# A recommender tower on one core: four of the seven pair products as three single-pass matmuls over a rounded part and a rest

## The chip, the cores and the metric

The kernel runs on one core of a Trainium2 chip. The metric is the device time of one launch in microseconds (us). The time before is 670.05 us, the median of three runs (666.95 to 670.15).

## The reference, cut to what matters

For 512 samples, 39 embedding rows of 16 numbers are gathered from 39 tables. Three cross layers follow, and their sums over the embedding dimension go through a small MLP (400 to 512 to 256 to 1).

```
e = stack([tbl_i[ids[:, i]] for i in range(39)], axis=1)     # 512 x 39 x 16
x0 = xk = e
for W in (f0, f1, f2):                                       # 128 outputs each
    z  = einsum('bfd,bgd->bfgd', x0, xk).reshape(b, f*g, d)
    xk = einsum('bpd,pm->bmd', z, W)
    outs.append(xk)
result = concatenate(outs, axis=1).sum(-1)                   # 512 x 384
h = relu(concatenate([result, dense_ctx], 1) @ W_top1 + b_top1)
y = relu(h @ W_top2 + b_top2) @ W_top3
```

The change is about the first layer, whose inner product is over pairs of x0 with itself. The kernel uses the symmetry of the pairs: it forms the products of each field with the field `s` places further on, for 20 shifts.

## The kernel before, in words

Eight samples of 16 dimensions make a tile of 128 columns. Three tiles make a step of 384 columns, so there are 64 tiles and 22 steps (s = 0 to 21), the last with one tile. Steps 0 and 1 and the last ones are written out and the others loop.

**The first layer** of a step is done one step ahead, in the step before. SyncE brings the gathered rows through a scratch tensor in HBM into `x0_rep` and `x0_shifted`. VectorE multiplies the two, chunk by chunk (`multiply_pairs`, L540), into one of three buffers of `pairs`, 117x384 in f32. There are seven chunks. TensorE sums them into one PSUM tile (`sum_pairs`, L686) with one f32 matmul each; the profile shows such a matmul as two records, named `x_ps`. ScalarE then rounds the sum to `x1_hi` (L434, the type fp32r) and VectorE makes the rest `x1_lo` (L547).

**The second layer** of a step is 30 positions, called `at`: three tiles (t) of ten chunks (c), at = 10t + c. At each position TensorE makes one chunk of `y` with three single-pass fp32r matmuls (L698, L699, L700): high part by high weights, high part by low weights, low part by high weights. Its output goes to one of five PSUM banks in turn. Chunk 9 is 384 columns wide, the others 512. What takes a chunk up is fixed by c:

- c = 2, 5, 8: VectorE, four multiply-adds out of PSUM (L577)
- c = 0, 1: ScalarE, four multiplications straight into the accumulators (L461)
- c = 3, 6, 9: ScalarE multiplies into `prod` (L461), VectorE adds it (L584)
- c = 4, 7: ScalarE multiplies into `prod` (L461), GpSimd adds it (L379)

After a tile VectorE merges the two accumulators (L591), folds them in the next tile at c = 2 (L597) and c = 3 (L604), and TensorE's `make_s` (L708) follows at c = 8.

**The order on each engine** is written out by hand and every engine runs strictly in that order. The lists `AT_MULTIPLY` and `AT_SUM` say behind which position VectorE multiplies a pair chunk and behind which TensorE sums it. GpSimd has four slots per step in which it starts gathers for later steps (L369), each just ahead of one of its adds; a slot can also copy a row of indices first (L357):

```
for t in range(tiles_of(s)):
    for i, c in enumerate(c for c in range(Y_CHUNKS) if KIND[c] == ADD_G):
        if i < 2:
            at = t * 2 + i
            ... take_rows / gather of GATHERS_AT[at] ...
        add(s, par, t, c)
```

With two such chunks in a tile, the slots stand ahead of the adds of positions 4, 7, 14, 17, 24 and 27.

After the last step comes the third layer (39 groups of three fp32r matmuls, L770 to L772) and the MLP.

Of the kernel before, what the change touches and what calls it, by code (L numbers as in the profile page):

```python
# [32 lines left out]
BATCH, FIELDS, DIM, CROSS, CONTEXT = 512, 39, 16, 128, 16  # L33
HIDDEN1, HIDDEN2 = 512, 256
P = 128
# [43 lines left out]


AT_ROWS = 2
AT_MULTIPLY = [2, 3, 5, 8, 11, 14, 17]
AT_SUM = [7, 10, 13, 16, 19, 22, 25]
AT_R0 = 29


# [7 lines left out]
def program(nc, ids, offsets, table, identity, w0_upper, w0_lower, w1, w2, dense, wt1,  # L94
# [4 lines left out]
    with ctx:  # L99
        def sb(name, shape, dtype):  # L100
            return ctx.enter_context(nc.sbuf_tensor(name, shape, dtype))
# [4 lines left out]
        def sem(name):  # L106
            return ctx.enter_context(nc.semaphore(name))
# [5 lines left out]
        identity_sb = sb("identity_sb", [GF, GF], f32)  # L113
        w0 = sb("w0", [GF, PAIR_CHUNKS * CROSS], f32)
        pairs = sb("pairs", [GF, PAIR_BUFS, GROUPS * P], f32)
        w1_hi = sb("w1_hi", [P, FIELDS * CROSS], f32r)
        with ExitStack() as until_layer_2:
            w1_lo = until_layer_2.enter_context(
# [76 lines left out]
        g_op = sem("g_op")  # L195
        ones_set = sem("ones_set")
        w0_ready = sem("w0_ready")
        w1_hi_ready = sem("w1_hi_ready")
        w1_lo_ready = sem("w1_lo_ready")
        transposed = sem("transposed")  # L200
# [26 lines left out]
        def pair_rows(c):  # L227

            return GF

        def wait(engine, semaphore, value):

# [118 lines left out]
        @block.gpsimd  # L351
        def _(gp):
            def take_rows(s, par, pair):

                wait(gp, gather_done[par], pair * SPT * 16)
                gp.sem_inc(waits_over, 1)
                nc.gpsimd.tensor_copy(rows_now[:, par, :],  # L357
                                      rows_sb[:, bass.ds(s * SPT, SPT)]).then_inc(rows_taken, 1)

            def gather(s, par, pair, which):  # L360

                gp.wait_ge(rows_taken, s + 1)


                wait(gp, transposed, s - 1)
                wait(gp, scratch_written[par], pair * 2 * 16)
                gp.sem_inc(waits_over, 1)
                for r in which:
                    nc.gpsimd.indirect_dma_start(  # L369
                        out=gathered[:, par, r * DIM:(r + 1) * DIM], out_offset=None, in_=table,  # L370
                        in_offset=bass.IndirectOffsetOnAxis(ap=rows_now[:, par, r:r + 1], axis=0),
                    ).then_inc(gather_done[par], 16)

            def add(s, par, t, c):
                n, tp = s * GROUPS + t, (par * GROUPS + t) % 2
                width = chunk_fields(c) * CROSS
                gp.wait_ge(prod_ready, n * PRODUCTS + PRODUCTS_TO[c])
                wait(gp, g_op, n * G_OPS + G_OPS_TO[c] - 1)
                nc.gpsimd.tensor_tensor(acc_g[:, tp, 0:width], acc_g[:, tp, 0:width],  # L379
                                        prod[:, SLOT[c], 0:width], ALU.add).then_inc(g_op, 1)  # L380

            def step(s, par, pair):


# [4 lines that stand above are left out]
                            if GATHERS_AT[at][0] >= GATHERS_BEGUN:  # L389
                                if has(s, 2):  # L390
                                    gather(s + 2, par, pair + 1, GATHERS_AT[at])
                            elif has(s, 3):
                                if GATHERS_AT[at][0] == 0:
                                    take_rows(s + 3, 1 - par, pair + 1 + par)
                                gather(s + 3, 1 - par, pair + 1 + par, GATHERS_AT[at])
                        add(s, par, t, c)

            gp.wait_ge(ids_loaded, 32)
            nc.gpsimd.tensor_tensor(rows_sb[:, :], ids_sb[:, :],
                                    offsets_sb[:, :].to_broadcast([GF, STEPS * SPT]),  # L400
                                    ALU.add).then_inc(rows_known, 1)
            gp.wait_ge(rows_known, 1)
            take_rows(0, 0, 0)
            gather(0, 0, 0, range(SPT))
            take_rows(1, 1, 0)
            gather(1, 1, 0, range(SPT))
            take_rows(2, 0, 1)
            gather(2, 0, 1, range(GATHERS_BEGUN))
            run_steps(gp, step, 2)


            for i in range(FIELDS // W2_FIELDS):
                cols = slice(i * W2_FIELDS * CROSS, (i + 1) * W2_FIELDS * CROSS)
                gp.wait_ge(w2_hi_ready, i + 1)
                nc.gpsimd.tensor_tensor(
                    w2_lo[:, cols], w2_raw[:, cols],
                    w2_hi[:, cols], ALU.subtract).then_inc(w2_lo_ready, 1)

        @block.scalar
        def _(act):  # L420
# [10 lines left out]
            def round_x1(s, par):  # L431
                width = tiles_of(s) * P
                act.wait_ge(pairs_used, (s + 1) * PAIR_CHUNKS)
                nc.scalar.activation(x1_hi[:, par, 0:width], x1_ps[:, 0:width],  # L434
                                     ACT.Copy).then_inc(x1_hi_ready, 1)
# [54 lines left out]
                                     ACT.Copy).then_inc(w1_hi_ready, 1)  # L490
            act.wait_ge(ones_set, 1)
            copy_rows(0, 0, 0)
            round_x1(0, 0)
            run_steps(act, step)

# [31 lines left out]
        def _(dve):  # L527
            def multiply_pairs(s, par, c):
                width, rows, buf = tiles_of(s) * P, pair_rows(c), c % PAIR_BUFS
                if isinstance(s, int) and s == 0 and c < FIRST_CHUNKS:  # L530
                    dve.wait_ge(x0_first_loaded, 2 * 16)
                else:
                    dve.wait_ge(x0_loaded, loads_to(s))
                if c >= PAIR_BUFS:
                    dve.wait_ge(pairs_used, s * PAIR_CHUNKS + c - PAIR_BUFS + 1)
                else:
                    wait(dve, pairs_used, (s - 1) * PAIR_CHUNKS + max(
                        i for i in range(PAIR_CHUNKS) if i % PAIR_BUFS == c) + 1)
                begin = c * GROUPS * P
                nc.vector.tensor_tensor(pairs[0:rows, buf, 0:width], x0_rep[0:rows, 0:width],  # L540
                                        x0_shifted[0:rows, begin:begin + width],
                                        ALU.mult).then_inc(pairs_ready, 1)

            def rest_of_x1(s, par):
                width = tiles_of(s) * P
# [61 lines left out]
            def step(s, par, pair):  # L607
                dve.wait_ge(rows_copied, s + 1)
                for t in range(tiles_of(s)):
                    for c in range(Y_CHUNKS):  # L610
                        at = t * Y_CHUNKS + c
                        if KIND[c] in (MULT_V, ADD_V):
                            accumulate(s, par, t, c)

                        n, before = s * GROUPS + t, (par * GROUPS + t + 1) % 2
                        if c == AT_FOLD and (t or not isinstance(s, int) or s):
                            fold(n - 1, before)
                        if c == AT_X2 and (t or not isinstance(s, int) or s):
                            make_x2(n - 1, before)
                        if has(s, 1):  # L620
                            if at in AT_MULTIPLY:
                                multiply_pairs(s + 1, 1 - par, AT_MULTIPLY.index(at))
                            if at == AT_SUM[-1]:
                                rest_of_x1(s + 1, 1 - par)
                            if at == AT_R0:
                                sum_x1(s + 1, 1 - par)
                    merge(n, (par * GROUPS + t) % 2)
# [11 lines left out]
                                        ALU.subtract).then_inc(w1_lo_ready, 1)  # L639
            for c in range(PAIR_CHUNKS):  # L640
                multiply_pairs(0, 0, c)
            rest_of_x1(0, 0)
            sum_x1(0, 0)
            run_steps(dve, step)
# [24 lines left out]
        def _(pe):  # L669
# [8 lines left out]
            def sum_pairs(s, par, c):  # L678
                width, rows, i = tiles_of(s) * P, pair_rows(c), s * PAIR_CHUNKS + c
                if c == 0:  # L680
                    wait(pe, r0_ready, s)
                out, buf = x1_ps[:, 0:width], c % PAIR_BUFS
                w = slice(c * CROSS, (c + 1) * CROSS)
                first, final = c == 0, c == PAIR_CHUNKS - 1
                pe.wait_ge(pairs_ready, i + 1)
                mm(out, w0[0:rows, w], pairs[0:rows, buf, 0:width], start=first,  # L686
                   stop=final).then_inc(pairs_used, 1)

            def y_chunk(s, par, t, c):
                n, width = s * GROUPS + t, chunk_fields(c) * CROSS  # L690
# [160 lines left out]
```

## Time and profile before

| | |
|---|---|
| median of 3 runs | 670.05 us (666.95 to 670.15) |
| the profiled execution: time, span | 671.02 us, 669.0 us |
| TensorE busy | 95% of the span |
| VectorE busy | 83% |
| ScalarE busy | 82% |
| GpSimd busy | 57% |
| mean granted TensorE clock | 0.992 of full speed |

A busy share counts the time in which an instruction of the engine is on record. A TensorE record lasts longer than the spacing between two matmuls, as they are pipelined; the spacing of starts, and the chain, tell what a matmul costs. A record of VectorE or GpSimd can include time in which the instruction was held up. Line numbers are those of the kernel before.

### The profile page before, as it was taken

To read this page: it belongs to the slowest core of one execution; us is meant where nothing else is said; L and a number is where in the kernel's file an instruction comes from. 1 tells how busy PE (TensorE), PEld (TensorE's weight loads), DVE (VectorE), ACT (ScalarE), POOL (GpSimd) and SP (SyncE) were. 2 spreads that over 40 slices of the span, in tenths; PEclk is the share of its full clock that TensorE was granted. 3 is DMA by queue.
4 is the path that set the end of the run, shared out by engine and by line. 5 is a ranking of instruction groups with operands and counts; after the bars stand their busy time and mean duration, and the time that the engine had idled before them with its cause. 6 is when DMAs were issued, how large, how long until landed. Compare 5 with 4: busy or idle time off the path is not lost.

```text
span 669.0 us, 13133 instructions
## 1 busy us (share of the span) xinstructions
PE 635.7 (95%) x2599; PEld 480.3 (72%) x2599; DVE 556.6 (83%) x1400; ACT 545.4 (82%) x1895; POOL 383.3 (57%) x344
## 2 busy tenths in 40 slices
PE   0589999999999999999999999999999999999998
PEld 0557777777777777777777777777777777785663
DVE  4139989889889898898998988988989889887892
ACT  3047988989989889899898898998998989997671
POOL 6744665655656666556667565565666655234420
PEclk9989999999999999999999999999999999999999
DMA  6452031230230312302212113033021120203000
GB/s 214 96 178 89 19 95 28 75 98 11 89 89 14 94 29 71 96 11 89 68 36 93 35 66 96 11 89 91 15 91 42 59 96 11 87 4 154 0 1 0
DMA packets 29576, 44.03 MB, mean 66 GB/s; under 512 B 16701, under 2 KB 25574, under 8 KB 26971
## 3 DMA queue, kind: packets, MB, share of 16 engines
q1 hardware_dynamic: 23924, 42.46, 19.6%
q0 software_dynamic: 5632, 1.35, 2.7%
q8 instruction: 7, 0.11, 0.1%
q14 instruction: 13, 0.11, 0.0%
HBM read 40.42 MB, written 2.00 MB: 63 GB/s over the span
## 4 chain that ended last, share of the span: by engine, by line
PE 89%; DVE 4%; DMA 3%; POOL 1%; issue 1%; SPq 0%; ACT 0%; DVEq 0%; POOLq 0%
PE y_ps L699 21%; PE y_ps L698 21%; PE y_ps L700 21%; PE x_ps L686 14%; PE s_ps L708 5%; DVE s_lo L651 3%; DMA x_shifted<-x_scratch 2%; POOL gathered L369 1%; PE y_ps L782 1%; DMA gathered<-in_table,rows_now 0%; PE y_ps L770 0%; PE y_ps L772 0%; PE y_ps L771 0%; PE y_ps L748 0%; DVE acc_v L584 0%
## 5 line engine op out<-in xcount | busy, mean ns | idle before, releaser
L461 ACT ACTIVATE prod<-y_ps,x_rows 128x128 f32<-128x128 f32 x1216 | 339.2, 396 | 41.5 <-PE y_ps L700 34.0
L698 PE MATMUL y_ps<-w_hi,x_hi 128*128 128x512 f32 (+1 forms) x640 | 307.9, 481 | 2.5 <-DVE acc_v L577 1.3
L379 POOL TENSOR_TENSOR acc_g<-acc_g,prod 128x512 f32<-128x512 f32 x128 | 172.7, 1349 | 181.9 <-ACT prod L461 180.5
L699 PE MATMUL y_ps<-w_lo,x_hi 128*128 128x512 f32 (+1 forms) x640 | 249.6, 390 | 0.0
L700 PE MATMUL y_ps<-w_hi,x_lo 128*128 128x512 f32 (+1 forms) x640 | 249.1, 389 | 0.0
L369 POOL DMA_INDIRECT gathered<-in_table,rows_now x176 | 189.2, 1075 | 57.7 <-issue 34.6
L577 DVE SCALAR_TENSOR_TENSOR acc_v<-y_ps,x_rows,acc_v 128x128 f32<-128x128 f32 x768 | 215.3, 342 | 4.9 <-PE y_ps L700 2.5
L584 DVE TENSOR_TENSOR acc_v<-acc_v,prod 128x512 f32<-128x512 f32 (+1 forms) x192 | 135.8, 707 | 51.3 <-ACT prod L461 50.7
L698 PEld LDWEIGHTS y_ps<-w_hi,x_hi 128*128 128x128 f32 x640 | 120.3, 188 | 45.6 <-ACT x_hi L434 1.8
L699 PEld LDWEIGHTS y_ps<-w_lo,x_hi 128*128 128x128 f32 x640 | 120.7, 189 | 40.5
L700 PEld LDWEIGHTS y_ps<-w_hi,x_lo 128*128 128x128 f32 x640 | 120.2, 188 | 25.6
L686 PE MATMUL x_ps<-pairs,w 117*128 117x384 f32 (+1 forms) x308 | 123.7, 487 | 6.0 <-DVE pairs L540 6.0
L540 DVE TENSOR_TENSOR pairs<-x_rep,x_shifted 117x384 f32<-117x384 f32 (+1 forms) x154 | 92.7, 603 | 19.7 <-DMA x_shifted<-x_scratch 17.5
L461 ACT ACTIVATE acc_v<-y_ps,x_rows 128x128 f32<-128x128 f32 x256 | 73.6, 382 | 10.9 <-PE y_ps L700 10.8
L461 ACT ACTIVATE acc_g<-y_ps,x_rows 128x128 f32<-128x128 f32 x256 | 74.5, 397 | 0.8 <-PE y_ps L700 0.2
L686 PEld LDWEIGHTS x_ps<-pairs,w 117*128 117x128 f32 x308 | 59.2, 194 | 20.5 <-issue 9.2
L591 DVE TENSOR_TENSOR acc_v<-acc_v,acc_g 128x512 f32<-128x512 f32 x64 | 44.0, 687 | 4.9
L708 PE MATMUL s_ps<-x_diag,x 128*128 128x320 f32 x128 | 45.0, 433 | 0.0
L440 ACT ACTIVATE S<-s_ps 128x320 f32 (+1 forms) x64 | 29.2, 456 | 13.2 <-PE s_ps L708 11.0
L651 DVE TENSOR_TENSOR s_lo<-S,s_hi 128x512 fp32r<-128x512 f32 x39 | 33.3, 924 | 6.6 <-ACT s_hi L511 6.6
L511 ACT ACTIVATE s_hi<-S 128x512 fp32r<-128x512 f32 x39 | 23.8, 626 | 7.8 <-PE y_ps L772 6.7
L708 PEld LDWEIGHTS s_ps<-x_diag,x 128*128 128x128 f32 x128 | 24.1, 189 | 6.6 <-issue 0.8
(66 smaller groups left out, 265.8 us busy)
## 6 DMA issues: line engine op xcount, KB each, us to landing
x_shifted<-x_scratch SPq DMA_DIRECT2D x21, 1228.5 KB
x_rep<-x_scratch SPq DMA_DIRECT2D x22, 175.5 KB
gathered<-in_table,rows_now POOLq DMA_INDIRECT x176, 2.6
x_diag<-x_rows SPq DMA_DIRECT2D x176, 7.5 KB
S<-in_w SPq DMA_DIRECT2D x3, 832.0 KB, 8.5
w_raw<-in_w SPq DMA_DIRECT2D x1, 1344.0 KB, 7.5
x_scratch<-gathered SPq DMA_DIRECT2D x22, 58.5 KB
wt_sb<-in_wt SPq DMA_DIRECT2D x1, 768.0 KB, 4.6
```

What stands on the lines that cost most here:

```text
L369: nc.gpsimd.indirect_dma_start(out=gathered[:, par, r * DIM:(r + 1) * DIM], out_offset=None, in_=table, in_offset=bass.IndirectOffsetOnAxi ...
L379: nc.gpsimd.tensor_tensor(acc_g[:, tp, 0:width], acc_g[:, tp, 0:width], prod[:, SLOT[c], 0:width], ALU.add).then_inc(g_op, 1)
L461: last = nc.scalar.activation(into[:, i * CROSS:(i + 1) * CROSS], y_bank(c)[:, i * CROSS:(i + 1) * CROSS], ACT.Copy, scale=x0_rows[:, par, ...
L540: nc.vector.tensor_tensor(pairs[0:rows, buf, 0:width], x0_rep[0:rows, 0:width], x0_shifted[0:rows, begin:begin + width], ALU.mult).then_in ...
L577: nc.vector.scalar_tensor_tensor(lane, y_bank(c)[:, i * CROSS:(i + 1) * CROSS], x0_rows[:, par, t, f:f + 1], lane, ALU.mult, ALU.add).then ...
L584: nc.vector.tensor_tensor(acc_v[:, tp, lanes], acc_v[:, tp, lanes], prod[:, SLOT[c], lanes], ALU.add).then_inc(v_op, 1)
L651: nc.vector.tensor_tensor(s_lo[:, f, :], S[:, f, :], s_hi[:, f % S_BUFS, :], ALU.subtract).then_inc(s_lo_ready, 1)
L686: mm(out, w0[0:rows, w], pairs[0:rows, buf, 0:width], start=first, stop=final).then_inc(pairs_used, 1)
L698: mm(y, hi, w1_hi[:, w], start=True, stop=False)
L699: mm(y, hi, w1_lo[:, w], start=False, stop=False)
L700: mm(y, lo, w1_hi[:, w], start=False, stop=True).then_inc(y_for_vector if KIND[c] == MULT_V else y_for_scalar, 1)
L708: mm(s_ps[:, 0:SPT * FCOLS], x2[:, tp, :], x0_diag[:, par, t, :], start=True, stop=True).then_inc(s_made, 1)
```

## The change

Chunks 0 to 3 of the pairs are no longer one f32 matmul each, for all steps but the first. GpSimd copies the chunk into a tile of type fp32r (`round_pairs`), which rounds it; VectorE subtracts that from the chunk (`rest_of_pairs`); TensorE makes three fp32r matmuls of the two parts and the two parts of the weights. The weights are split once, ahead of the first step, by ScalarE and VectorE. Each part has two buffers. The positions of the pair work move, and a buffer of `pairs` is free when the rest is made and no longer when the matmul is done.

```diff
-AT_MULTIPLY = [2, 3, 5, 8, 11, 14, 17]
-AT_SUM = [7, 10, 13, 16, 19, 22, 25]
+SPLIT_CHUNKS = 4
+SPLIT_BUFS = 2
+AT_MULTIPLY = [1, 2, 5, 8, 13, 16, 19]
+AT_REST = [5, 8, 12, 15]
+AT_SUM = [7, 11, 14, 17, 19, 22, 25]
+ROUND_AT = [(0,), (1,), (2,), (3,), (), ()]
...
+        def splits_to(s, c):
+            return (s - 1) * SPLIT_CHUNKS + c + 1
...
+            def round_pairs(s, c):                                  # GpSimd
+                width = tiles_of(s) * P
+                gp.wait_ge(pairs_ready, s * PAIR_CHUNKS + c + 1)
+                gp.sem_inc(waits_over, 1)
+                if c >= SPLIT_BUFS:
+                    gp.wait_ge(pairs_used, s * PAIR_CHUNKS + c - SPLIT_BUFS + 1)
+                else:
+                    gp.wait_ge(pairs_used, s * PAIR_CHUNKS)
+                gp.sem_inc(waits_over, 1)
+                nc.gpsimd.tensor_copy(pairs_hi[:, c % SPLIT_BUFS, 0:width],
+                                      pairs[:, c % PAIR_BUFS, 0:width]).then_inc(pairs_hi_ready, 1)
...
                                 gather(s + 3, 1 - par, pair + 1 + par, GATHERS_AT[at])
+                            if has(s, 1):
+                                for chunk in ROUND_AT[at]:
+                                    round_pairs(s + 1, chunk)
                         add(s, par, t, c)
...
+            act.wait_ge(w0_ready, 1)                                # ScalarE, once
+            nc.scalar.activation(w0_hi[:, :], w0[:, 0:SPLIT_CHUNKS * CROSS],
+                                 ACT.Copy).then_inc(w0_hi_ready, 1)
...
                 if c >= PAIR_BUFS:                                  # VectorE, multiply_pairs
-                    dve.wait_ge(pairs_used, s * PAIR_CHUNKS + c - PAIR_BUFS + 1)
+                    if c - PAIR_BUFS < SPLIT_CHUNKS and not (isinstance(s, int) and s == 0):
+                        dve.wait_ge(pairs_lo_ready, splits_to(s, c - PAIR_BUFS))
+                    else:
+                        dve.wait_ge(pairs_used, s * PAIR_CHUNKS + c - PAIR_BUFS + 1)
...
+            def rest_of_pairs(s, c):                                # VectorE
+                width = tiles_of(s) * P
+                dve.wait_ge(pairs_hi_ready, splits_to(s, c))
+                if c >= SPLIT_BUFS:
+                    dve.wait_ge(pairs_used, s * PAIR_CHUNKS + c - SPLIT_BUFS + 1)
+                else:
+                    dve.wait_ge(pairs_used, s * PAIR_CHUNKS)
+                nc.vector.tensor_tensor(pairs_lo[:, c % SPLIT_BUFS, 0:width],
+                                        pairs[:, c % PAIR_BUFS, 0:width],
+                                        pairs_hi[:, c % SPLIT_BUFS, 0:width],
+                                        ALU.subtract).then_inc(pairs_lo_ready, 1)
...
                         if has(s, 1):
+                            if at in AT_REST:
+                                rest_of_pairs(s + 1, AT_REST.index(at))
                             if at in AT_MULTIPLY:
                                 multiply_pairs(s + 1, 1 - par, AT_MULTIPLY.index(at))
...
+            dve.wait_ge(w0_hi_ready, 1)                             # VectorE, once
+            nc.vector.tensor_tensor(w0_lo[:, :], w0[:, 0:SPLIT_CHUNKS * CROSS], w0_hi[:, :],
+                                    ALU.subtract).then_inc(w0_lo_ready, 1)
...
-                pe.wait_ge(pairs_ready, i + 1)                      # TensorE, sum_pairs
-                mm(out, w0[0:rows, w], pairs[0:rows, buf, 0:width], start=first,
-                   stop=final).then_inc(pairs_used, 1)
+                if c < SPLIT_CHUNKS and not (isinstance(s, int) and s == 0):
+                    pe.wait_ge(pairs_lo_ready, splits_to(s, c))
+                    if isinstance(s, int) and s == 1:
+                        pe.wait_ge(w0_lo_ready, 1)
+                    hi = pairs_hi[0:rows, c % SPLIT_BUFS, 0:width]
+                    lo = pairs_lo[0:rows, c % SPLIT_BUFS, 0:width]
+                    mm(out, w0_hi[0:rows, w], hi, start=first, stop=False)
+                    mm(out, w0_lo[0:rows, w], hi, start=False, stop=False)
+                    mm(out, w0_hi[0:rows, w], lo, start=False, stop=final).then_inc(pairs_used, 1)
+                else:
+                    pe.wait_ge(pairs_ready, i + 1)
+                    mm(out, w0[0:rows, w], pairs[0:rows, buf, 0:width], start=first,
+                       stop=final).then_inc(pairs_used, 1)
```

## Rows read from the trace of the kernel before

**Rows 1.** The page: busy times, and the chain that ended last.

```profile
PE 635.7 (95%) x2599; PEld 480.3 (72%) x2599; DVE 556.6 (83%) x1400; ACT 545.4 (82%) x1895; POOL 383.3 (57%) x344
...
PE y_ps L699 21%; PE y_ps L698 21%; PE y_ps L700 21%; PE x_ps L686 14%; PE s_ps L708 5%; DVE s_lo L651 3%; DMA x_shifted<-x_scratch 2%; POOL gathered L369 1%; PE y_ps L782 1%; DMA gathered<-in_table,rows_now 0%; PE y_ps L770 0%; PE y_ps L772 0%; PE y_ps L771 0%; PE y_ps L748 0%; DVE acc_v L584 0%
```

**Rows 2.** Busy time by stretch: stretch, its length, then each engine (instructions).

```profile
419.00:526.00 107.00, 107.00 (x446) 82.79 (x445) 95.08 (x253) 95.70 (x347) 66.70 (x61) 1.00 0.22 62
```

**Rows 3.** The chain in order of time, 360 to 395 us: start, length, what.

```profile
369.40 0.23 PE y_ps L700
369.63 0.65 PE x_ps L686 x2
```

**Rows 4.** Timeline of TensorE around a 384-wide chunk: start, record length, what.

```profile
310.00 0.34 PE L699 MATMUL y_ps<-w_lo,x_hi 128*128 128x384 f32 x1
310.18 0.34 PE L700 MATMUL y_ps<-w_hi,x_lo 128*128 128x384 f32 x1
```

**Rows 5.** Timeline of TensorE, one step: the two transposes; first, fourth and sixth sum.

```profile
339.15 0.26 PE L675 MATMUL rows_ps<-identity_sb,gathered 117*128 117x117 f32 x1
...
365.84 0.26 PE L675 MATMUL rows_ps<-identity_sb,gathered 117*128 117x117 f32 x1
369.47 0.81 PE L686 MATMUL x_ps<-pairs,w 117*128 117x384 f32 x2
...
378.04 0.81 PE L686 MATMUL x_ps<-pairs,w 117*128 117x384 f32 x2
...
383.88 0.81 PE L686 MATMUL x_ps<-pairs,w 117*128 117x384 f32 x2
```

**Rows 6.** Timeline of VectorE, same step, from position 29 of the step before to 5.

```profile
365.03 0.57 DVE L584 TENSOR_TENSOR acc_v<-acc_v,prod 128x384 f32<-128x384 f32 x1 [0.36 <-ACT prod L461]
...
366.59 1.11 DVE L577 SCALAR_TENSOR_TENSOR acc_v<-y_ps,x_rows,acc_v 128x128 f32<-128x128 f32 x4
367.63 0.41 DVE L597 TENSOR_TENSOR acc_v<-acc_v 128x256 f32<-128x256 f32 x1
367.96 0.55 DVE L540 TENSOR_TENSOR pairs<-x_rep,x_shifted 117x384 f32<-117x384 f32 x1
368.43 0.68 DVE L584 TENSOR_TENSOR acc_v<-acc_v,prod 128x512 f32<-128x512 f32 x1
...
369.70 1.12 DVE L577 SCALAR_TENSOR_TENSOR acc_v<-y_ps,x_rows,acc_v 128x128 f32<-128x128 f32 x4
370.74 0.60 DVE L540 TENSOR_TENSOR pairs<-x_rep,x_shifted 117x384 f32<-117x384 f32 x1
```

**Rows 7.** Timeline of VectorE, same step, positions 19 and 22.

```profile
382.42 0.97 DVE L584 TENSOR_TENSOR acc_v<-acc_v,prod 128x384 f32<-128x384 f32 x1 [0.65 <-ACT prod L461]
...
384.18 1.12 DVE L577 SCALAR_TENSOR_TENSOR acc_v<-y_ps,x_rows,acc_v 128x128 f32<-128x128 f32 x4
```

**Rows 8.** Timeline of VectorE where the first pair chunk for step 1 is multiplied.

```profile
47.33 0.56 DVE L540 TENSOR_TENSOR pairs<-x_rep,x_shifted 117x384 f32<-117x384 f32 x1 [3.74 <-DMA x_shifted<-x_scratch]
```

**Rows 9.** Timeline of TensorE where that chunk is summed.

```profile
48.03 0.88 PE L686 MATMUL x_ps<-pairs,w 117*128 117x384 f32 x2 [2.06 <-DVE pairs L540]
```

**Rows 10.** Timeline of GpSimd, same step, positions 14 to 17.

```profile
378.24 1.27 POOL L379 TENSOR_TENSOR acc_g<-acc_g,prod 128x512 f32<-128x512 f32 x1 [3.39 <-ACT prod L461]
379.46 0.18 POOL L357 COPY rows_now<-rows_sb 117x8 int32 x1
380.62 1.02 POOL L369 DMA_INDIRECT gathered<-in_table,rows_now  x1 [0.98 <-POOL rows_now L357]
381.68 1.29 POOL L379 TENSOR_TENSOR acc_g<-acc_g,prod 128x512 f32<-128x512 f32 x1
```

**Rows 11.** Timeline of ScalarE, same step: positions 14, then 23 and 24 together.

```profile
376.92 1.15 ACT L461 ACTIVATE prod<-y_ps,x_rows 128x128 f32<-128x128 f32 x4 [0.20 <-PE y_ps L700]
...
385.51 2.18 ACT L461 ACTIVATE prod<-y_ps,x_rows 128x128 f32<-128x128 f32 x8 [0.65 <-PE y_ps L700]
```

**Rows 12.** Timeline of GpSimd at 625 us, in the third layer.

```profile
627.34 1.04 POOL L415 TENSOR_TENSOR w_lo<-w_raw,w_hi 128x384 fp32r<-128x384 f32 x1 [0.98 <-ACT w_hi L501]
```

More of the change, by code:

```diff
@@ L115, in program @@
         pairs = sb("pairs", [GF, PAIR_BUFS, GROUPS * P], f32)
+        w0_hi = sb("w0_hi", [GF, SPLIT_CHUNKS * CROSS], f32r)
+        w0_lo = sb("w0_lo", [GF, SPLIT_CHUNKS * CROSS], f32r)
+        pairs_hi = sb("pairs_hi", [GF, SPLIT_BUFS, GROUPS * P], f32r)
+        pairs_lo = sb("pairs_lo", [GF, SPLIT_BUFS, GROUPS * P], f32r)
         w1_hi = sb("w1_hi", [P, FIELDS * CROSS], f32r)
@@ L197, in program @@
         w0_ready = sem("w0_ready")
+        w0_hi_ready, w0_lo_ready = sem("w0_hi_ready"), sem("w0_lo_ready")
+        pairs_hi_ready, pairs_lo_ready = sem("pairs_hi_ready"), sem("pairs_lo_ready")
         w1_hi_ready = sem("w1_hi_ready")
```

## The prediction

> **What bounds the kernel now.** I read the page first, for the chain that ended last: TensorE holds 89% of it, and the pair products (L686) 14% [rows 1]. The table of stretches then shows that this is no average over different stages: from 419 to 526 us TensorE is on record all 107 us, VectorE 95.1, ScalarE 95.7, GpSimd 66.7 [rows 2], and the two other thirds of the loop read alike. So the loop runs at TensorE's pace, with the two others 11% below it. A step lasts 365.84 - 339.15 = 26.7 us [rows 5], and VectorE has some 3 us of it free.
>
> The chain in order of time gives the spacings: 0.23 us for one single-pass matmul of 512 columns, so 0.70 for a position, and 0.65 for one f32 pair product of 384 columns [rows 3]. At 384 columns a single-pass matmul starts 0.175 us after the one ahead (310.00 to 310.18, one of three such starts that lie 0.17 to 0.18 apart) [rows 4].
>
> I call S0 to S6 the sums of a step, M0 to M6 its multiplications, and for the split chunks H0 to H3 GpSimd's rounding and R0 to R3 VectorE's rest. y5 is TensorE's chunk at position 5, and so on.
>
> **What the change gives.** Three matmuls of 384 columns take 3 x 0.175 = 0.525 us instead of 0.65. That is 0.125 for a chunk and 0.50 for a step, or 10 us over the 20 steps that prepare a full-width one. The Trainium skill, TensorE: Matmul & The Clock Gate, section Back-to-back issue gap, puts a warm single pass at N/2.4 + 2.5 ns, 0.1625 us here, which would make it 13 us; rows 4 decide. The splitting of the weights, one instruction of ScalarE and one of VectorE, comes once, ahead of step 0, where both wait for the first pair sum: I take 0, and its bound is about 1 us (two instructions of 512 columns, at 0.7 us or less like L584 [rows 6]).
>
> **What it adds to engines.** VectorE gets four subtractions of the shape of M, 0.47 us from start to start (367.96 to 368.43) [rows 6], 1.9 us a step. That fits into its 3 us if only the shares count. They don't, since each engine goes strictly in its order: TensorE stops at S0 until R0 is made. So I lay the new order over one traced step.
>
> **S0.** TensorE comes to it at 369.47 [rows 5]. R0 stands behind VectorE's multiply-adds of position 5. Those start at 369.70 and the next instruction at 370.74 [rows 6]. M0 and M1 stand ahead of them before and after the change, so moving M0 in front of position 2 changes nothing there. The lateness is not a backlog that a slower TensorE would work off: it comes from the last add of the step before (365.03, which waited for ScalarE) and the unbroken run behind it, and it restarts in each step. After R0 starts at 370.74, TensorE can start 0.70 us later (the pair chunk at 47.33 was summed from 48.03) [rows 8, 9], at 371.44. TensorE stands still for 1.97 us. H0 runs at about the time of the fold and M1 and may hold them; between 0 and 0.5, I take 0.25.
>
> **S1.** R1 starts 0.53 + 0.70 (y8) + 0.30 + 1.04 = 2.57 us after S0's start, and S1 may start at 3.27. The 0.30 is from the end of a y to VectorE's start on it (383.88 to 384.18) [rows 5, 7], the 1.04 the four multiply-adds [rows 6]. TensorE has S0, y8, make_s (5% of the chain over 64 tiles: 0.52 [rows 1]), y9, y10 and y11 to do, 3.7 us. No stall, with 0.4 to spare.
>
> **S2.** It stands behind y14, and R2 behind position 12 and a fold. From the end of y12: 0.30, the multiply-adds 1.04, the fold 0.33 [rows 6], then 0.70, makes 2.37. TensorE is there after two chunks, 1.40. Stall 0.97.
>
> **S3.** H3 stands in the fourth of GpSimd's slots, behind the add of position 14, an index copy and a gather. From the end of y14: ScalarE multiplies positions 13 and 14 back to back, 2.18 for both [rows 11], from 0.27 after y13, which ended 0.70 earlier: 1.75. GpSimd's add starts 0.17 later [rows 10, 11]; then 1.22 to the copy, 1.16 to the gather, 1.02 + 0.04 to what comes next [rows 10]: 5.36. H3 itself is not in the trace. The nearest rows are the copy of 8 columns, 0.18 [rows 10], and a two-input subtraction of 384 columns, 1.04 [rows 12]; with one input instead of two I take the middle, 0.5, and keep both ends. H3 ends at 5.86.
>
> Who is next matters. GpSimd's add of position 17 has been ready by then and starts about 0.04 later; R3 must first see the semaphore. The trace shows that such a pair excludes each other: VectorE's add at 382.42 lasts 0.97 and ends at 383.39, 0.42 behind the end of GpSimd's add (381.68 + 1.29 = 382.97) [rows 7, 10], where the same shape takes 0.57 elsewhere [rows 6]. So R3 waits: 5.90 + 1.29 + 0.42 = 7.61, and TensorE starts 0.14 later (47.33 + 0.56 to 48.03) [rows 8, 9], at 7.75. It was there at 0.97 + 0.53 + 3 x 0.70 = 3.60. Stall 4.15. The Trainium skill, SBUF — State Buffer, section Who interferes with whom, has the same as a rule: a VectorE instruction with two SBUF inputs and a GpSimd one that reads SBUF hold each other out for a whole instruction, the first to issue wins. The trace agrees, by the 0.42 above. By that rule the sum hangs on who issues first; R3 first is rival 1.
>
> **Moved or hidden.** M6 goes from position 17 to 19, and SyncE starts the next transfers into `x0_shifted` behind it. Those have been early: in the loop no multiplication waits for them, and with steps some 7 us longer they have more time. 0. What is behind R3 on VectorE (position 16, M5, position 18) is not late next, since TensorE itself stands.
>
> **The sum.** A step: -0.50 + 1.97 + 0.25 + 0.97 + 4.15 = +6.84. It holds for steps 1 to 18: 123.1 us. In step 0, S0 moves from 48.03 to about 51.65 (47.33 + 0.47, then 1.04 + 0.47 + 0.60 + 1.04 up to R0, + 0.70), of which some 1.3 us take the place of a wait of TensorE for a bank that follows it now: +2.3, with the rest about +7. In step 19 GpSimd has no copy and no gather ahead of H3: S3's stall is 1.75 + 0.17 + 1.22 + 0.5 + 0.15 + 0.70 - 3.60 = 0.9, the step +3.6. Step 20 works on 128 columns, where every pair instruction is shorter: about +3. Together +137. The span goes from 669.0 to 806, the profiled execution's own time from 671.0 to 808; the median of the runs is 1 us lower: 807.
>
> **Rivals.** (1) R3 gets in ahead of GpSimd's add of position 17. Then S3 may start at 5.86 + 0.15 + 0.70 = 6.71, the stall is 3.1, a step +5.8, all in all +118: 788. Against it: the 0.04 us in which GpSimd goes on [rows 10]. (2) It is worse than the sum: H takes 1.0 (+0.5 at S3, +0.25 at S0), or the exclusion hits R0 or R1 too, as R1 has 0.4 to spare and GpSimd's add is 1.3 long. +7.6 or more a step: 825 to 840. (3) Milder: a gather or the adds come earlier in the shifted schedule than I laid them, and a stall halves: 700 to 768. (4) The other side: the rests are ready when TensorE comes, and only the 0.50 us a step is left: 660. For it speaks that VectorE has 3 us a step free and needs 1.9. It decides as soon as the stalls are under 0.50 us a step together, and S0's alone is 1.97, read straight from the trace.
>
> **How the numbers follow.** The forecast 0.50, rival 1 0.25, rival 2 0.12, rival 3 0.08, rival 4 0.03, no change 0.02. The forecast's own range is 798 to 822. The range goes down to 770 (rival 1 with H at 0.18 and nothing at S0: -0.50 + 1.97 + 0.97 + 2.8 = 5.2 a step, 94 + 12) and up to 838 (rival 2). 0.5%, 3.4 us, is about what a measurement here tells from no change. Faster 0.03, same 0.02, slower 0.95.
>
> **What would show it.** TensorE is no longer on record all the time: in a step of about 33.5 us it waits in front of the first matmul of S0 (about 2 us), S2 (1) and S3 (4), each released by VectorE's rest, and hardly at S1. VectorE waits for GpSimd's copy ahead of R3, and R3's record ends 0.42 behind the end of a GpSimd add. The copies take 0.2 to 1.0. The three matmuls of a chunk start 0.175 apart. I am wrong if TensorE waits only once a step, or if H3 starts ahead of the gather.

## The result: 42% slower, twice the loss that was forecast

The changed kernel takes 949.56 us (median of 4 runs, 946.25 to 950.02) against 668.84 us (4 runs, 666.95 to 670.15). The ratio is 1.419, with a 95% interval of 1.4136 to 1.4243. Forecast were 807 us and a range of 770 to 838. The sign was right; of 281 us lost, 137 had been accounted for, and no rival came near: the worst one was priced at 825 to 840.

The page of the changed kernel, busy time, then the granted clock in tenths over 40 slices:

```profile
PE 730.0 (77%) x2683; PEld 556.8 (59%) x2683; DVE 659.5 (70%) x1485; ACT 539.3 (57%) x1896; POOL 429.1 (45%) x428
...
PEclk9978888887888888788887888888788888889999
```

No engine is full any more [rows 1]: each has become idle for part of the time. And the clock line holds 7s and 8s through the whole loop; it stood at full speed before, where the mean was 0.992. It is 0.858 now.

Who waited, in total, for the changed kernel (what waited, for whom: us, times, longest):

```profile
PE x_ps L745 <- DVE pairs_lo L588: 180.9, 62, 4.8
```

TensorE waits 62 times for the rests, three times a step, 181 us of the 279 that the span has grown. One step of its timeline (start, record length, what, idle time before):

```profile
411.83 0.26 PE L729 MATMUL rows_ps<-identity_sb,gathered 117*128 117x117 f32 x1
...
415.23 0.39 PE L764 MATMUL y_ps<-w_hi,x_lo 128*128 128x512 f32 x1
420.44 0.69 PE L745 MATMUL x_ps<-pairs_hi,w_hi 117*128 117x384 f32 x1 [4.82 <-DVE pairs_lo L588]
...
426.21 0.34 PE L745 MATMUL x_ps<-pairs_hi,w_hi 117*128 117x384 f32 x1
...
429.72 0.44 PE L745 MATMUL x_ps<-pairs_hi,w_hi 117*128 117x384 f32 x1 [0.71 <-DVE pairs_lo L588]
430.00 0.34 PE L746 MATMUL x_ps<-pairs_hi,w_lo 117*128 117x384 f32 x1
430.18 0.34 PE L747 MATMUL x_ps<-pairs_lo,w_hi 117*128 117x384 f32 x1
...
436.55 0.69 PE L745 MATMUL x_ps<-pairs_hi,w_hi 117*128 117x384 f32 x1 [3.93 <-DVE pairs_lo L588]
...
452.79 0.27 PE L729 MATMUL rows_ps<-identity_sb,gathered 117*128 117x117 f32 x1
```

These answer to [rows 5]. S0 starts at 420.44, 4.98 us after position 7 ended (415.23 + 0.23); S1 waits for nothing; S2 waits 0.9, S3 4.1. The step takes 452.79 - 411.83 = 40.96 us, 14.3 more than before. The three waits make 10.0 of it and the cheaper products give back 0.5. The other 4.8 stand in the clock. Four stretches of that step (length; then busy time of TensorE, its weight loads, VectorE, ScalarE, GpSimd; granted clock, DMA):

```profile
418.00:420.40 2.40, 0.00 (x0) 0.00 (x0) 2.40 (x3) 0.00 (x0) 2.21 (x4) 0.50 0.03 3
420.40:424.80 4.40, 4.36 (x11) 3.68 (x12) 2.68 (x8) 0.44 (x1) 1.36 (x2) 0.51 0.02 2
424.80:434.70 9.90, 7.10 (x31) 5.31 (x30) 6.10 (x16) 7.31 (x27) 2.96 (x4) 1.00 0.08 15
436.50:441.30 4.80, 4.75 (x12) 4.07 (x13) 2.19 (x6) 0.44 (x1) 1.88 (x2) 0.50 0.03 3
```

While TensorE stands at S0 and at S3 its clock falls to 0.5, that is 1.2 GHz (at S0 it is 0.97 from 416 to 418 us and 0.50 from 418.0 to 420.4; at S3 it is 0.61 from 434.5 to 436.5), and it stays there for 4.4 and 4.8 us of work behind the wait. Work at half speed loses half of its time: 2.2 + 2.4 = 4.6 us a step. It shows in the spacing:

```profile
421.99 0.63 PE L763 MATMUL y_ps<-w_lo,x_hi 128*128 128x512 f32 x1
422.42 0.63 PE L764 MATMUL y_ps<-w_hi,x_lo 128*128 128x512 f32 x1
```

0.43 us from start to start, where it was 0.23 [rows 3].

Why S0 waits 5 us and not 2 is on VectorE's timeline. Fold, M1, the add of position 3, second fold, position 5, R0; and further down R3:

```profile
414.10 0.72 DVE L646 TENSOR_TENSOR acc_v<-acc_v 128x256 f32<-128x256 f32 x1
414.74 0.55 DVE L576 TENSOR_TENSOR pairs<-x_rep,x_shifted 117x384 f32<-117x384 f32 x1
415.21 0.68 DVE L633 TENSOR_TENSOR acc_v<-acc_v,prod 128x512 f32<-128x512 f32 x1
415.81 1.35 DVE L653 TENSOR_TENSOR x<-acc_v 128x128 f32<-128x128 f32 x1
417.09 1.12 DVE L626 SCALAR_TENSOR_TENSOR acc_v<-y_ps,x_rows,acc_v 128x128 f32<-128x128 f32 x4
418.12 2.26 DVE L588 TENSOR_TENSOR pairs_lo<-pairs,pairs_hi 117x384 fp32r<-117x384 f32 x1
...
434.97 1.53 DVE L588 TENSOR_TENSOR pairs_lo<-pairs,pairs_hi 117x384 fp32r<-117x384 f32 x1 [2.50 <-POOL pairs_hi L406]
```

GpSimd's timeline beside it (a CAST is the rounding):

```profile
415.36 1.66 POOL L393 TENSOR_TENSOR acc_g<-acc_g,prod 128x512 f32<-128x512 f32 x1 [0.83 <-ACT prod L491]
417.20 1.01 POOL L383 DMA_INDIRECT gathered<-in_table,rows_now  x1 [0.18 <-issue]
418.22 0.51 POOL L406 CAST pairs_hi<-pairs 117x384 fp32r<-117x384 f32 x1
418.69 1.27 POOL L393 TENSOR_TENSOR acc_g<-acc_g,prod 128x512 f32<-128x512 f32 x1
...
434.33 0.51 POOL L406 CAST pairs_hi<-pairs 117x384 fp32r<-117x384 f32 x1
434.81 1.26 POOL L393 TENSOR_TENSOR acc_g<-acc_g,prod 128x512 f32<-128x512 f32 x1
```

The second fold takes 1.35 us instead of 0.28 and ends 0.14 behind GpSimd's add (415.36 + 1.66 = 417.02). R0 takes 2.26 instead of 0.55 and ends 0.42 behind the next add (418.69 + 1.27 = 419.96), as the add at 382.42 did before [rows 7, 10]. R0 was held over two GpSimd instructions, H1 and the add. With the first fold's 0.3 these are 3.1 us.

### The profile page after: what moved, and what is told of

Same layout as the page of the kernel before. It is cut to its first block, busy times and chain, and to the rows that moved or that the text cites. A ratio compares the mean times of both kernels' runs of the same rounds, so it can differ in the third digit from the quotient of the medians.

```text
span 947.9 us, 13862 instructions
## 1 busy us (share of the span) xinstructions
PE 730.0 (77%) x2683; PEld 556.8 (59%) x2683; DVE 659.5 (70%) x1485; ACT 539.3 (57%) x1896; POOL 429.1 (45%) x428
## 3 DMA queue, kind: packets, MB, share of 16 engines
q0 software_dynamic: 5632, 1.35, 1.5%
## 4 chain that ended last, share of the span: by engine, by line
PE 47%; DVE 17%; ACT 16%; issue 14%; POOL 3%; DMA 1%; DVEq 1%; ACTq 0%; SPq 0%; POOLq 0%
ACT prod L491 11%; PE y_ps L762 9%; PE y_ps L763 9%; PE y_ps L764 9%; DVE pairs_lo L588 8%; PE x_ps L750 5%; PE s_ps L772 4%; DVE acc_v L626 4%; PE x_ps L745 4%; DVE s_lo L705 2%; PE x_ps L747 2%; PE x_ps L746 2%; ACT acc_v L491 2%; POOL gathered L383 1%; ACT acc_g L491 1%
## 5 line engine op out<-in xcount | busy, mean ns | idle before, releaser
L763 PE MATMUL y_ps<-w_lo,x_hi 128*128 128x512 f32 (+1 forms) x640 | 265.8, 415 | 0.0
L764 PE MATMUL y_ps<-w_hi,x_lo 128*128 128x512 f32 (+1 forms) x640 | 264.5, 413 | 0.0
L745 PE MATMUL x_ps<-pairs_hi,w_hi 117*128 117x384 f32 (+1 forms) x84 | 44.0, 524 | 184.4 <-DVE pairs_lo L588 180.9
L762 PEld LDWEIGHTS y_ps<-w_hi,x_hi 128*128 128x128 f32 x640 | 136.3, 213 | 43.9 <-issue 13.2
L763 PEld LDWEIGHTS y_ps<-w_lo,x_hi 128*128 128x128 f32 x640 | 133.1, 208 | 34.9 <-issue 8.8
L745 PEld LDWEIGHTS x_ps<-pairs_hi,w_hi 117*128 117x128 f32 x84 | 19.6, 234 | 212.8 <-DVE pairs_lo L588 201.2
L588 DVE TENSOR_TENSOR pairs_lo<-pairs,pairs_hi 117x384 fp32r<-117x384 f32 (+1 forms) x84 | 95.6, 1138 | 48.0 <-POOL pairs_hi L406 48.0
L750 PE MATMUL x_ps<-pairs,w 117*128 117x384 f32 (+1 forms) x140 | 64.9, 559 | 3.4 <-DVE pairs L576 3.4
L772 PE MATMUL s_ps<-x_diag,x 128*128 128x320 f32 x128 | 66.6, 615 | 0.0
L406 POOL CAST pairs_hi<-pairs 117x384 fp32r<-117x384 f32 (+1 forms) x84 | 42.0, 501 | 22.7 <-PE x_ps L747 13.3
```

The source lines that it names most:

```text
L588: nc.vector.tensor_tensor(pairs_lo[:, c % SPLIT_BUFS, 0:width], pairs[:, c % PAIR_BUFS, 0:width], pairs_hi[:, c % SPLIT_BUFS, 0:width], AL ...
L745: mm(out, w0_hi[0:rows, w], hi, start=first, stop=False)
L762: mm(y, hi, w1_hi[:, w], start=True, stop=False)
L763: mm(y, hi, w1_lo[:, w], start=False, stop=False)
L764: mm(y, lo, w1_hi[:, w], start=False, stop=True).then_inc(y_for_vector if KIND[c] == MULT_V else y_for_scalar, 1)
L772: mm(s_ps[:, 0:SPT * FCOLS], x2[:, tp, :], x0_diag[:, par, t, :], start=True, stop=True).then_inc(s_made, 1)
```

## The experiments

The kernels of one group ran on one chip, beside the kernel before. The step lengths in the text are from the profiles.

**1. Keep TensorE busy while it waits.** Matmuls on idle data fill a part of the waits at S0 and S3; their output is not used.

```diff
+FILL = {0: 15, 3: 12}
...
+                    if FILL.get(c):
+                        pe.wait_ge(rows_copied, s + 1)
+                        for _ in range(FILL[c]):
+                            mm(rows_ps[:, :], w1_hi[:, 0:P], w1_hi[:, 0:4 * P], start=True, stop=True)
                     pe.wait_ge(pairs_lo_ready, splits_to(s, c))
```

> The changed kernel, with 15 single-pass matmuls of 512 columns on idle data (3.5 us) ahead of TensorE's wait at the first pair sum of a step, and 12 (2.8 us) ahead of the wait at the fourth; their output is not used. Both stretches lie inside the waits of 4.96 and 4.09 us that the trace after shows. Theory A, the lower clock behind each long wait costs time of its own (4.6 us of the 14.3 a step): the granted clock goes back to 0.97 or more and the time falls by 20 x 4.6 to about 860 us, with the two waits 1.3 to 1.5 us long. Theory B, the low clock costs nothing, since TensorE would wait for VectorE's chain anyway: the clock rises, the time stays at 940 to 955.

Measured: 867.57 us (ratio to before 1.299, 1.285 to 1.313), with 567 matmuls more. Timeline of TensorE:

```profile
371.48 0.26 PE L730 MATMUL rows_ps<-identity_sb,gathered 117*128 117x117 f32 x1
375.11 3.57 PE L744 MATMUL rows_ps<-w_hi 128*128 128x512 f32 x15
380.12 0.45 PE L750 MATMUL x_ps<-pairs_hi,w_hi 117*128 117x384 f32 x1 [1.44 <-DVE pairs_lo L589]
...
383.92 0.34 PE L750 MATMUL x_ps<-pairs_hi,w_hi 117*128 117x384 f32 x1
...
390.16 2.89 PE L744 MATMUL rows_ps<-w_hi 128*128 128x512 f32 x12
394.27 0.45 PE L750 MATMUL x_ps<-pairs_hi,w_hi 117*128 117x384 f32 x1 [1.22 <-DVE pairs_lo L589]
...
408.06 0.26 PE L730 MATMUL rows_ps<-identity_sb,gathered 117*128 117x117 f32 x1
```

And the loop from 205 to 526 us:

```profile
205.00:526.00 321.00, 292.40 (x1253) 229.79 (x1252) 256.19 (x589) 206.22 (x757) 171.45 (x170) 1.00 0.15 46
```

The clock stays at full speed and 82 us come back, 4.1 a step in the mean and 4.4 in this one (36.58 us). The wait in front of S0 is as long as it was: S0 starts 8.64 us after the step's transpose, 8.61 in the changed kernel. What is shorter is the work behind the waits: 3.80 us from S0 to S1 instead of 5.77, and 13.79 from S3 to the next transpose instead of 16.24. Theory A holds: the low clock costs what the table of stretches says.

**2. Round on ScalarE.** The same four roundings, at the positions shown.

```diff
-ROUND_AT = [(0,), (1,), (2,), (3,), (), ()]
+ROUND_AT = [3, 6, 10, 13]
...
+                nc.scalar.activation(pairs_hi[:, c % SPLIT_BUFS, 0:width],
+                                     pairs[:, c % PAIR_BUFS, 0:width],
+                                     ACT.Copy).then_inc(pairs_hi_ready, 1)
...
```

> The changed kernel with the four roundings of a step on ScalarE (behind positions 3, 6, 10 and 13) instead of GpSimd. Theory A, two of three waits are made by GpSimd: by its order (a gather and an index copy ahead of the fourth rounding) and by the exclusion of its instructions and VectorE's two-input ones: the wait at the first sum falls from 4.96 to 2 to 3 us, at the third it stays at 0.9, at the fourth it falls from 4.1 to 0.6, no wait is long enough for the clock to fall, a step takes 30 to 31 us and the kernel 735 to 765. Theory B, the waits come from VectorE's load and order alone: the first wait stays above 4 us and the time above 850.

Measured: 753.25 us (1.128, 1.118 to 1.138). TensorE's waits, and R0 on VectorE's timeline:

```profile
PE x_ps L755 <- DVE pairs_lo L598: 59.7, 63, 2.3
```

```profile
417.82 0.69 DVE L598 TENSOR_TENSOR pairs_lo<-pairs,pairs_hi 117x384 fp32r<-117x384 f32 x1
```

Waits of 181 us become 60. In the step at 413 us S0 waits 1.87, S2 0.71 and S3 0.37: at S0 and S2 about the values that the bare order of VectorE gives. Theory A holds for the waits and the time, but not for the clock, which it had left untouched. Behind the wait of 1.87 us TensorE runs for a while at the lower clock (length, engines, clock, as above), and the mean over the kernel is 0.977:

```profile
420.00:425.00 5.00, 5.00 (x19) 4.06 (x18) 3.09 (x8) 2.61 (x9) 1.72 (x2) 0.75 0.07 8
```

**3. All the work, but no wait for the rest.** TensorE sums plain products; GpSimd rounds and VectorE subtracts for nobody. A buffer of `pairs` is again free when its matmul is done, as in the kernel before. The positions stay those of the change.

```diff
-                    if c - PAIR_BUFS < SPLIT_CHUNKS and not (isinstance(s, int) and s == 0):
-                        dve.wait_ge(pairs_lo_ready, splits_to(s, c - PAIR_BUFS))
-                    else:
-                        dve.wait_ge(pairs_used, s * PAIR_CHUNKS + c - PAIR_BUFS + 1)
+                    dve.wait_ge(pairs_used, s * PAIR_CHUNKS + c - PAIR_BUFS + 1)
...
-                if c < SPLIT_CHUNKS and not (isinstance(s, int) and s == 0):
+                if False:
                     pe.wait_ge(pairs_lo_ready, splits_to(s, c))
```

> The changed kernel, but TensorE sums all seven chunks with the plain f32 product, as before, and waits for the multiplication alone; GpSimd still rounds and VectorE still makes the rests, which nobody reads. Theory A, the wait for the rest does the harm and not the added load: 672 to 690 us. Theory B, VectorE with 1.9 us more a step and its exclusion with GpSimd is the bound: 28 us or more a step, over 700 us.

Measured: 745.14 us (1.116, 1.094 to 1.137), 78 us or 3.9 a step more than before. I had expected under 690, and theory B's over 700 is what came. The loop, with VectorE on record 294.6 of 321 us:

```profile
205.00:526.00 321.00, 299.69 (x1176) 216.58 (x1175) 294.56 (x710) 249.77 (x910) 216.95 (x203) 0.99 0.17 52
```

TensorE waits for no rest, but for what stands behind the rests on VectorE: 25.9 us in total for multiplications (6.0 before) and 19.5 for PSUM banks that VectorE empties late (1.3 before). VectorE itself stands 29 us in total for GpSimd's rounding. In the step at 329 us its R3 waits 2.79 for H3 and is then held; M5 comes behind it (350.79), and TensorE stands for M5 at S5:

```profile
348.64 1.63 DVE L585 TENSOR_TENSOR pairs_lo<-pairs,pairs_hi 117x384 fp32r<-117x384 f32 x1 [2.79 <-POOL pairs_hi L406]
```

```profile
351.39 0.91 PE L747 MATMUL x_ps<-pairs,w 117*128 117x384 f32 x2 [2.29 <-DVE pairs L573]
```

So over 75 us come without any wait for a rest: from the added work, the exclusions, GpSimd's late fourth rounding and the moved positions together. No run has the moved positions alone.

**4. Rounding ahead of the gathers.**

```diff
                             at = t * 2 + i
+                            if has(s, 1):
+                                for chunk in ROUND_AT[at]:
+                                    round_pairs(s + 1, chunk)
                             if GATHERS_AT[at][0] >= GATHERS_BEGUN:
...
```

> The changed kernel with each rounding ahead of the index copy and gathers of its slot instead of behind them. Theory A, GpSimd's order makes the fourth wait: it falls from 4.1 to 1 us or less, and with it the second stretch of low clock (2.5 us a step) goes: step 34 to 36 us, the kernel 820 to 860. Theory B, the exclusion with the add behind it makes it: the wait stays above 2.5 us, the kernel above 900.

Measured: 821.22 us (1.230, 1.219 to 1.241). TensorE's third and fourth sum, VectorE's add of position 9 and R2, and GpSimd's adds ahead of their ends:

```profile
434.21 0.44 PE L745 MATMUL x_ps<-pairs_hi,w_hi 117*128 117x384 f32 x1 [3.58 <-DVE pairs_lo L588]
...
438.25 0.52 PE L745 MATMUL x_ps<-pairs_hi,w_hi 117*128 117x384 f32 x1
```

```profile
428.08 2.27 DVE L633 TENSOR_TENSOR acc_v<-acc_v,prod 128x384 f32<-128x384 f32 x1
...
432.55 1.61 DVE L588 TENSOR_TENSOR pairs_lo<-pairs,pairs_hi 117x384 fp32r<-117x384 f32 x1
```

```profile
428.61 1.31 POOL L393 TENSOR_TENSOR acc_g<-acc_g,prod 128x512 f32<-128x512 f32 x1
...
432.39 1.35 POOL L393 TENSOR_TENSOR acc_g<-acc_g,prod 128x512 f32<-128x512 f32 x1 [0.25 <-ACT prod L491]
```

The time is theory A's and S3 no longer waits at all. But the picture is not quite its own: S2's wait grew from 0.9 to 3.6. VectorE is held twice on the way to it. The add of position 9 takes 2.27 where it took 0.56 in the changed kernel, and ends 0.43 behind a GpSimd add (428.61 + 1.31 = 429.92); R2 takes 1.61 instead of 0.55, behind the next one (ends 433.74, R2 at 434.16, again 0.42 later). That is 1.7 + 1.1 of the 2.7 us. And the low clock now follows S2: from 435.69 to 438.25 us the starts are 0.42 to 0.43 us apart. At full speed TensorE would have been at S3 1.4 us earlier and ahead of R3 (on record from 437.06), so some 0.8 us of wait are hidden there (an estimate from these starts). GpSimd's order made S3's wait; exclusion put part of it elsewhere.

**5. Both edits of 2 and 3.** ScalarE rounds, TensorE waits for no rest. The multiplications wait as in experiment 3.

```diff
-ROUND_AT = [(0,), (1,), (2,), (3,), (), ()]
+ROUND_AT = [3, 6, 10, 13]
...
-                if c < SPLIT_CHUNKS and not (isinstance(s, int) and s == 0):
+                if False:
                     pe.wait_ge(pairs_lo_ready, splits_to(s, c))
```

> The kernel with ScalarE's roundings at the positions of the change, but TensorE sums all chunks with the plain product and waits for no rest (the rests are made and not read). With GpSimd's roundings the same took 745 us. Theory A, GpSimd's late fourth rounding, for which VectorE stands and cannot empty PSUM banks, made that: 670 to 685 us here. Theory B, the added work of VectorE made it: above 720 us.

Measured: 703.82 us (1.051, 1.040 to 1.062), between both theories, which both missed. Without GpSimd's roundings 43 of the 78 us of experiment 3 are gone; 35 are left, of VectorE's own load and of something that I had put at 0. VectorE's timeline:

```profile
441.20 0.56 DVE L583 TENSOR_TENSOR pairs<-x_rep,x_shifted 117x384 f32<-117x384 f32 x1 [1.43 <-DMA x_shifted<-x_scratch]
```

TensorE's own waits are for PSUM banks: 25.1 us, 27 times (1.3 before). M0 waits for the transfer into `x0_shifted`, which starts behind M6, now at position 19. The waits for it are 17 with 28.4 us in total, of which 12.7 are the one at the start: 16 of about 1 us. In the changed kernel itself a step is so long that the transfer is early.

**6. More room between rest and sum.** The plain chunks are summed first, and the last ones are split (four, three or two of them), ScalarE rounding; once GpSimd does it, ahead of the gathers of its slots. The multiplications move too: M6 comes at position 16, not 19.

```diff
-SPLIT_CHUNKS = 4
+SPLIT_FROM, SPLIT_CHUNKS = 3, 4      # the kernel with two: 5, 2
-AT_MULTIPLY = [1, 2, 5, 8, 13, 16, 19]
-AT_REST = [5, 8, 12, 15]
-AT_SUM = [7, 11, 14, 17, 19, 22, 25]
+AT_MULTIPLY = [2, 5, 8, 9, 11, 14, 16]   # with two: [2, 5, 8, 9, 11, 13, 16]
+AT_REST = [12, 15, 18, 21]               # with three: [15, 18, 21], with two: [17, 20]
+AT_SUM = [7, 10, 13, 16, 19, 22, 25]
+ROUND_AT = [10, 13, 16, 19]              # with three: [13, 16, 19], with two: [14, 18]
...
```

> The split is made for the last four chunks instead of the first four, with ScalarE rounding: the three plain products are summed first (positions 7, 10, 13), the split ones at 16, 19, 22, 25, each three or four positions behind its rest (12, 15, 18, 21). Theory A, the harm was the distance between the rest and the sum, and the engines have room for the work: TensorE waits nowhere, a step falls to 26.2 us and the kernel to 658 to 662 us. Theory B, ScalarE (23.9 us a step and four roundings of 0.47, 25.8 in all) or VectorE (24 and 1.9) is too full to follow 26.2 us a step: 668 to 690 us.

> As the kernel with four late split chunks, but the last two alone: 0.25 us less for TensorE a step, half of the added work. Theory A (distance): 663 to 665 us. Theory B (fullness) leaves it between 664 and 672, since ScalarE has 24.8 us a step and VectorE 25.

> As the kernel with four late split chunks, but GpSimd rounds them, ahead of the gathers of its third to fifth slot. Theory A, distance alone counts: 658 to 664 us. Theory B, the exclusion of GpSimd's and VectorE's instructions costs VectorE up to 0.5 us a rounding where it has 2 us a step to give: 670 to 700 us.

> The kernel with the last two chunks split and rounded by ScalarE, taken again in more rounds: 20 steps of 0.25 us less is 5 us or 0.75%, a ratio of 0.992 to 0.993 with an interval that leaves out 1. If the first result was chance, the interval reaches 1.

> The same with the last three chunks split. By TensorE's own work it would gain 7.5 us (661 us, ratio 0.989). With four, VectorE (104.5 of 107 us on record) did not follow and it was 675; with two it had 98.7 of 107. If VectorE's load is what decides, three land at 101.5 of 107, which is close to the edge: 0.990 to 1.000.

| split, rounded by | median us | ratio to before (95%) |
|---|---|---|
| 4, GpSimd | 698.31 | 1.0425 (1.037 to 1.048) |
| 4, ScalarE | 675.54 | 1.0092 (1.0062 to 1.0122) |
| 3, ScalarE | 666.39 | 0.9963 (0.9936 to 0.9989) |
| 2, ScalarE | 664.43 | 0.9925 (0.9889 to 0.9961) |
| 2, ScalarE, again | 662.75 | 0.9902 (0.9863 to 0.9941) |

The loop with four split chunks, by GpSimd and by ScalarE, then with three and with two (behind the length stand TensorE, its weight loads and VectorE):

```profile
205.00:526.00 321.00, 304.40 (x1309) 239.58 (x1307) 315.64 (x764) 271.12 (x983) 220.09 (x215) 1.00 0.20 59
```

```profile
205.00:526.00 321.00, 313.02 (x1356) 249.40 (x1355) 313.53 (x791) 291.25 (x1061) 195.92 (x177) 1.00 0.22 60
```

```profile
205.00:526.00 321.00, 320.09 (x1374) 253.04 (x1373) 313.18 (x795) 298.24 (x1074) 201.93 (x182) 1.00 0.22 62
```

```profile
205.00:526.00 321.00, 321.00 (x1370) 253.62 (x1369) 297.29 (x789) 294.31 (x1066) 204.02 (x183) 1.00 0.21 62
```

With two chunks TensorE is on record without a gap and the gain is what its work gives: 4.0 and 6.1 us by the medians, 5 expected. The times with four chunks fall in theory B's ranges (675.5 and 698.3 us). Against the nearest kernel with the same engine rounding, the later and wider spaced sums take the loss from 86 us (experiment 2) to 7, and from 154 us (experiment 4) to 30; the moved multiplications are part of both. So distance is not the whole of it: of the 281 us experiment 2 had taken 196 by letting ScalarE round, and experiment 4 128 by rounding ahead of the gathers.

What is left with three and four chunks looks like VectorE's fullness, but the load does not say it: I had expected 101.5 of 107 us on record with three, and it is 104.4, as with four. The steps are 26.47 us with two, 26.57 with three and 27.13 with four, where TensorE's work would give 26.44, 26.32 and 26.19. The difference stands in one place. With three, TensorE ahead of S5, VectorE's R5, and GpSimd's add of position 17:

```profile
245.22 0.39 PE L768 MATMUL y_ps<-w_hi,x_lo 128*128 128x512 f32 x1
245.58 0.44 PE L749 MATMUL x_ps<-pairs_hi,w_hi 117*128 117x384 f32 x1
```

```profile
243.76 1.77 DVE L591 TENSOR_TENSOR pairs_lo<-pairs,pairs_hi 117x384 fp32r<-117x384 f32 x1
```

```profile
243.80 1.30 POOL L399 TENSOR_TENSOR acc_g<-acc_g,prod 128x512 f32<-128x512 f32 x1
```

R5, behind position 18, ends 0.43 behind the add (243.80 + 1.30 = 245.10), and S5 starts 0.05 behind R5. TensorE loses 0.24 us there (0.36 to S5's first start instead of 0.23, then 0.29 instead of 0.175), which is hidden under its records; with four it is 0.87 (249.32 to 250.32). That is nearly all of the shortfall in both. From 130 us on R5 takes 1.7 to 1.8 us in 16 of the 17 full-width steps, with three and with four. With two chunks the rests stand behind positions 17 and 20, and nearly all of them take 0.55. So what is left with ScalarE's rounding is a rest held by a GpSimd add once more; on a VectorE that has no time to spare it reaches TensorE. No run has three or four chunks with R5 elsewhere, so how much a better place would give is open.

Two late split chunks, rounded by ScalarE, are faster than both kernels, by 0.8 to 1.0% against the kernel before, with an interval below 1 in both groups. With three the gain is 0.4%, and its interval is also below 1.

## Why the prediction was wrong

By its own steps:

- **What the change gives**: right. The three matmuls start 0.175 apart (430.00 to 430.18), and with two split chunks and no wait the kernel gains what that says.
- **S1, S2, S3**: right in place and size: no wait, 0.9 for 0.97, 4.1 for 4.15. Experiment 4 shows that S3's comes from GpSimd's order, and R3 lost to the add of position 17 as laid out (434.81 + 1.26 + 0.42 = 436.49, S3 at 436.55). One part was luck: H3 was put at 0.5 between ends of 0.18 and 1.04, and measured 0.51.
- **S0**: mis-sized. The 1.97 that VectorE's order makes is there when ScalarE rounds (1.87). The term beside it, "between 0 and 0.5, I take 0.25", measured 3.1 us: the first fold held for 0.3, the second 1.1, R0 1.7. I let the exclusion act on R3 alone and put R0 into rival 2, at too low a price.
- **The clock**: a term that the prediction did not have at all, 4.6 us a step by the table of stretches, 4.4 by experiment 1. The prediction laid out waits of 2 and 4 us for an engine that had been at full speed without a break and left the speed behind the wait as it was. The Trainium skill, TensorE: Matmul & The Clock Gate, section Why this matters for your kernels, warns that idle gaps between bursts of matmuls bring the half clock back. This trace agrees: at S0 and S3 the granted clock falls from 1.00 to 0.50.
- **Moved or hidden, at 0**: right for this kernel only; experiment 5 shows 1 us a step as soon as the step is short.
- **Shares**: "that fits into its 3 us if only the shares count" was too kind. Experiments 3 and 5 have no wait for a rest and still lose 78 and 35 us.

The sum then reads -0.50 + 1.97 + 3.1 + 0.9 + 4.1 + 4.6 = 14.2 us a step, of 14.3 measured; over 20 steps 284 us, of 281.

Left open: how much of the 35 us in experiment 5 is VectorE's load, how much the moved positions and how much the late transfer; 16 of about 1 us are the last, at most.

## What to carry to other kernels

A pipeline in which one engine runs without a gap has no price list for waits: the first wait that is long enough also takes the clock, so a 10 us wait bill a step became 14. Before an operation is split into parts on three engines, lay out rest and consumer by distance, not by shares: here the split was 42% slower at two or three positions of distance, and 0.8 to 1% faster at five positions with half the chunks, rounded by ScalarE. These are three differences, and each counted. And a VectorE instruction with two SBUF inputs behind a GpSimd queue should be priced with the whole run of GpSimd instructions ahead of it, once for each such instruction on the path. That holds for a rest that another engine has rounded too: with three and four late chunks one GpSimd add ahead of one rest was nearly the whole remaining loss.

## What the runs showed of the hardware that I had not expected

- A GpSimd instruction that stands behind a gather went ahead of a VectorE instruction that is on record earlier: R0 is on record from 418.12, H1 from 418.22 (right behind the gather that ended at 418.21), and R0 ends 0.42 behind the add after H1. R0's record begins before VectorE's work ahead of it ends (417.09 + 1.12 = 418.21), so the two became free to run at about the same time. The Trainium skill, SBUF — State Buffer, section Who interferes with whom, says that the first to issue holds the other out; by the start of the records R0 was first, and it was held over both. Which of the two really issued first the trace does not show.
- A wait of 1.87 us (experiment 2) is already followed by a stretch at 0.75 of the clock, and the mean is 0.977 against 0.992 before; fillers on idle data keep it at 1.00 in the loop, and cost nothing here, where they end before the wait does (S0 8.64 us after the transpose, 8.61 without them).
- GpSimd rounds 117x384 elements in 0.50 us (the changed kernel), ScalarE in 0.54 to 0.57 (experiments 6 and 2).
